# Tile 0 of a four-layer conditional residual block: the sum and the turn made in PSUM, first loads by other queues

### Which function is being tuned?

```python
x = x + einsum('bnh,boh->bno', x, W[subj]) + b[subj]                 # layer 0, 256 x 256
h = relu(x @ W1[lang] + b1[lang])                                    # layer 1, 256 -> 64
s = x + h @ W2[lang] + b2[lang]
x = x + (s - mean(s)) * rsqrt(var(s) + 1e-5) * gamma[lang] + beta[lang]
h = gelu(x @ fc1_w.T + fc1_b)                                        # layer 2, 256 -> 1024
x = x + concat([h @ fc2_w.T + fc2_b, h @ ex_w[exp].T + ex_b[exp]])   # 192 + 64 columns
h = relu(x @ (wi + low-rank terms).T)                                # layer 3, 256 -> 1024
x = x + h @ (wo + low-rank terms).T                                  # 1024 -> 256
```

### What does the change do?

For tile 0 alone, l1b accumulates onto l0's PSUM banks, and the statistics and the centring read the sum there; the x1 copy, the sum s and the x2_tok pass are left out. A new stage x1_feat computes x1 a second time, feature-major, into the bank pair of ln_out; ln_out then adds the centred tile to it by matmuls whose moving operand is diag(1/std), which ScalarE makes. l1a goes ahead of b0. The fc2_0 weight is turned after the first up stage, its low half is made by VectorE in place of GpSimd, and fc1_1 follows one place later. The W1 and fc1_0 loads move from ScalarE's queue to SyncE's, the b1 and b2 rows to GpSimd's. The warming matmuls are 1 and 3 in place of 10, 1 and 7.

```diff
-KEEP_WARM = 10, 1, 7
+KEEP_WARM = 1, 3
...
-            ("w_hi", w0_), ("w_lo", w0_), ("b0", 0), ("l1a", 0), ("w_adapt", 0), ("b_fold", 0), ("h1", 0),
-            ("h1_lo", 0), ("l0", 0), ("x1_copy", 0), ("l1b", 0), ("s", 0), ("bias", 0), ("w_plain", fc1_0), ("w_hi", fc1_0),
-            ("x_in", 1), ("w_plain", fc2_0), ("stats", 0), ("w_hi", fc2_0), ("centre", 0), ("x2_tok", 0), ("w_lo", fc1_0),
-            ("w_lo", fc2_0), ("ln_out", 0), ("x2_hi", 0), ("x2_lo", 0), ("x2", 0), ("x_in_lo", 1)]
+            ("w_hi", w0_), ("w_lo", w0_), ("l1a", 0), ("b0", 0), ("w_adapt", 0), ("b_fold", 0), ("h1", 0),
+            ("h1_lo", 0), ("l0", 0), ("l1b", 0), ("bias", 0), ("w_plain", fc1_0), ("w_hi", fc1_0), ("x1_feat", 0),
+            ("stats", 0), ("centre", 0), ("diag", 0), ("ln_out", 0), ("w_lo", fc1_0), ("x2_hi", 0), ("x_in", 1),
+            ("x2_lo", 0), ("x_in_lo", 1)]
...
-    for at, piece in ((0, fc2_1), (1, fc1_1)):
+    for at, piece in ((0, fc2_0), (1, fc2_1), (2, fc1_1)):
         for name in ("w_plain", "w_hi", "w_lo"):
             put(at, name, piece)
+        if at == 0:
+            put(at, "x2", 0)
...
-BY_POOL = [(0, "fc2_0")]
+BY_POOL = []
...
+                 ("l1a", 0): 2, ("b_fold", 0): 1, ("l0", 0): 3, ("l1b", 0): 3, ("bias", 0): 2, ("ln_out", 0): 1,
+                 ("x_in", 1): 3}
...
-        if name == "w_plain":
+        if stage == ("l0", 0):
+            free = at
+        elif stage == ("l1b", 0):
+            free = PLAN.index(("centre", 0))
+        elif name == "w_plain":
...
+        def s_of(t, i):
+
+            return x_tok[:, t % 2, i, :] if t else pair(("l1b", 0))[:, i * D:(i + 1) * D]
...
+            sp.wait_ge(lang_loaded, 16)
+            lang = [sp.value_load(idx[0:1, B:B + 1], min_val=0, max_val=w1.shape[0] - 1)]
+            w1_loads(sp, lang[0], 0)
             sp.wait_ge(rows_zero, 1)
             b0_loads(sp, subj[0], 0)
-            sp.wait_ge(lang_loaded, 16)
-            lang = [sp.value_load(idx[0:1, B:B + 1], min_val=0, max_val=w1.shape[0] - 1)]
-            b1_load(sp, lang[0], 0)
             adapt_loads(sp, lang[0], 0)
-            b2_loads(sp, lang[0], 0)
+            load_piece(PIECE_NO[(0, "fc1_0")])
             load_x(1)
+            gamma_loads(sp, lang[0], 0)
             load_piece(PIECE_NO[(0, "fc2_0")])
-            gamma_loads(sp, lang[0], 0)
             beta_loads(sp, lang[0], 0)
...
-                                      stop=i % 2 == 1 and k == K - 1)
+                                      stop=arg > 0 and i % 2 == 1 and k == K - 1)
...
-                        mm(dst[:, i * D:(i + 1) * D], h1_hi[:, i * P:(i + 1) * P], w2_both[:], start=i % 2 == 0, stop=False)
+                        mm(dst[:, i * D:(i + 1) * D], h1_hi[:, i * P:(i + 1) * P], w2_both[:],
+                           start=arg > 0 and i % 2 == 0, stop=False)
...
+                elif name == "x1_feat":
+
+                    drained(pe, ("ln_out", 0))
+                    dst = pair(("ln_out", 0))
+                    for c in range(K):
+                        of = slice(c * P, (c + 1) * P)
+                        for k in range(K):
+                            exact(dst[:, c * TOKENS:(c + 1) * TOKENS], w0_hi[:, k, of], w0_lo[:, k, of],
+                                  res_hi[:, 0, k], res_lo[:, 0, k], k == 0, False)
+                elif stage == ("ln_out", 0):
+
+                    for k in range(K):
+                        for i in range(BLK):
+                            pe.wait_ge(centred, i + 1)
+                            pe.wait_ge(diag_ready, i + 1)
+                            last = mm(dst[:, k * TOKENS + i * P:k * TOKENS + (i + 1) * P], x_tok[:, 0, i, k * P:(k + 1) * P],
+                                      rstd_diag[:, i], start=False, stop=i == BLK - 1)
+                        if k == 0:
+                            last.then_inc(half_full, 1)
+                    last.then_inc(pair_full, 1)
                 elif name == "ln_out":
-                    if arg == 0:
-
-                        for n in range(KEEP_WARM[0]):
-                            keep_busy(dst)
...
-            act.wait_ge(lang_loaded, 16)
-            lang = act.value_load(idx[0:1, B:B + 1], min_val=0, max_val=w1.shape[0] - 1)
-            w1_loads(act, lang, 0)
-
-            fc1_first = raw[:, SLOT[(0, "fc1_0")]].rearrange("p (c h) -> p c h", c=CHUNKS // 2)
-            act.dma_start(fc1_first, fc1_w[0:HALF, :].rearrange("(c p) h -> p c h", p=P)).then_inc(raw_loaded[SLOT[(0, "fc1_0")]], 16)
...
+                elif name == "diag":
+                    act.wait_ge(rstd_ready, 1)
+                    for i in range(BLK):
+                        fn(rstd_diag[:, i], ident[:], ACT.Copy, scale=rstd[:, i:i + 1]).then_inc(diag_ready, 1)
...
-                        dve.wait_ge(s_full, 2 * arg + 2 * i // BLK + 1)
-                        v.bn_stats(stats[:, i, :], x_tok[:, arg % 2, i, :]).then_inc(stat_step, 1)
+                        if arg:
+                            dve.wait_ge(s_full, 2 * (arg - 1) + 2 * i // BLK + 1)
+                        else:
+                            wait_bank(dve, ("l1b", 0), 2 * i // BLK)
+                        v.bn_stats(stats[:, i, :], s_of(arg, i)).then_inc(stat_step, 1)
...
-                        v.scalar_tensor_tensor(out=x_tok[:, arg % 2, i, :], in0=x_tok[:, arg % 2, i, :],
+                        v.scalar_tensor_tensor(out=x_tok[:, arg % 2, i, :], in0=s_of(arg, i),
...
+            pool.wait_ge(lang_loaded, 16)
+            lang = pool.value_load(idx[0:1, B:B + 1], min_val=0, max_val=w1.shape[0] - 1)
+            b1_load(pool, lang, 0)
+            pool.wait_ge(rows_zero, 1)
+            b2_loads(pool, lang, 0)
```

More of the change, by code:

```diff
@@ L130 @@
 FIRST_UP = PLAN.index(("up", 0))
-BY_POOL = [(0, "fc2_0")]
+BY_POOL = []
 PROLOGUE_AREA = {("x_in", 0): 0, ("w_fold", 0): 2, ("w_plain", (0, "w0")): 3, ("w_plain", (0, "fc1_0")): 0, ("b0", 0): 1,
-                 ("l1a", 0): 2, ("b_fold", 0): 1, ("l0", 0): 3, ("l1b", 0): 1, ("bias", 0): 2, ("x_in", 1): 3,
-                 ("w_plain", (0, "fc2_0")): 2, ("ln_out", 0): 1}
+                 ("l1a", 0): 2, ("b_fold", 0): 1, ("l0", 0): 3, ("l1b", 0): 3, ("bias", 0): 2, ("ln_out", 0): 1,
+                 ("x_in", 1): 3}
 RELEASED_BY = {"x_in": "x_in_lo", "l1a": "h1", "l0": "x1_copy", "l1b": "s", "ln_out": "x2", "w_fold": "w_fold_lo"}
@@ L244, in build @@
         rstd = sb("rstd", [P, BLK])
+        rstd_diag = sb("rstd_diag", [P, BLK, P])
         res = sb("res", [P, RES_SLOTS, K, TOKENS])
@@ L261, in build @@
         bias_loaded = [sem(f"bias_loaded{b}") for b in range(B)]
-        b0_loaded = [sem(f"b0_loaded{b}") for b in range(B)]
+        b0_loaded, b1_loaded, b2_loaded = ([sem(f"b{n}_loaded{b}") for b in range(B)] for n in range(3))
         rest_loaded = [sem(f"rest_loaded{b}") for b in range(B)]
@@ L307, in build @@
         rstd_ready = sem("rstd_ready")
+        diag_ready = sem("diag_ready")
         x2_full, x2_hi, x2_lo = sem("x2_full"), sem("x2_hi"), sem("x2_lo")
@@ L435, in wait_released @@
             elif name == "l0":
-                pe.wait_ge(x1_copied, 2 * (arg + 1))
+                if arg:
+                    pe.wait_ge(x1_copied, 2 * arg)
+            elif stage == ("l1b", 0):
+                pe.wait_ge(centred, BLK)
             elif name == "l1b":
-                pe.wait_ge(s_full, 2 * (arg + 1))
+                pe.wait_ge(s_full, 2 * arg)
             elif name == "ln_out":
@@ L464, in b1_load @@
             q.dma_start(b0_raw[K:K + 1, b, :].rearrange("r (h a) -> r h a", h=2),
-                        b1[bass.ds(lang, 1)].unsqueeze(1).to_broadcast([1, 2, A])).then_inc(b0_loaded[b], 16)
+                        b1[bass.ds(lang, 1)].unsqueeze(1).to_broadcast([1, 2, A])).then_inc(b1_loaded[b], 16)
         def b2_loads(q, lang, b):
-            q.dma_start(row_raw[A:2 * A:BLOCK, 1, :], b2[bass.ds(lang, 1)].to_broadcast([2, D])).then_inc(rows_loaded[b], 16)
+            q.dma_start(row_raw[A:2 * A:BLOCK, 1, :], b2[bass.ds(lang, 1)].to_broadcast([2, D])).then_inc(b2_loaded[b], 16)
         def beta_loads(q, lang, b):
@@ L696, in _ @@
                 if name == "b0":
-                    pe.wait_ge(b0_loaded[arg], 16 * 2)
+                    pe.wait_ge(b0_loaded[arg], 16)
+                    pe.wait_ge(b1_loaded[arg], 16)
                     turn(dst[:, 0:K + 1], b0_raw[:, arg, :]).then_inc(pair_full, 1)
@@ L715, in _ @@
                     if arg == 0:
-                        for n in range(KEEP_WARM[1]):
+                        for n in range(KEEP_WARM[0]):
                             keep_busy(dst)
@@ L796, in _ @@
                     last.then_inc(pair_full, 1)
+                elif name == "x1_feat":
[16 more added lines that the diff above has]
+                    last.then_inc(pair_full, 1)
                 elif name == "ln_out":
-                    if arg == 0:
-                        for n in range(KEEP_WARM[0]):
-                            keep_busy(dst)
```

(23 more changed lines are left out.)

### What does the profiler show before the change?

The page is one execution under the profiler, slowest core; times in us unless marked ns, Lnnn a source line. Parts: engine busy times, 40 slices in busy tenths (PEclk is TensorE's granted clock), DMA queues, the critical chain, the costliest instruction groups (busy, mean ns, idle before and its releaser), DMA issues.

```text
span 236.1 us, 3384 instructions
## 1 busy us (share of the span) xinstructions
PE 227.5 (96%) x1162; PEld 190.1 (81%) x1162; DVE 137.3 (58%) x224; ACT 112.3 (48%) x180; POOL 34.4 (15%) x30
## 2 busy tenths in 40 slices
PE   7699999999999999999999999999999999999994
PEld 7599798877888898687788888888878888888993
DVE  1449669698758829946867528842734471226222
ACT  2567864685647644236468533255455353222220
POOL 4224102102004440500000000100033421000000
PEclk9999999999999999999999999999999999999999
DMA  4786574446367642110140000000410000003202
GB/s 137 198 299 100 79 106 104 73 66 107 57 96 119 82 73 26 17 15 0 27 65 0 0 4 1 0 0 0 69 22 0 0 0 3 0 0 59 33 0 89
DMA packets 65042, 12.56 MB, mean 53 GB/s; under 512 B 60650, under 2 KB 64578, under 8 KB 65026
## 3 DMA queue, kind: packets, MB, share of 16 engines
q1 hardware_dynamic: 63298, 11.17, 26.2%
q10 hardware_dynamic: 1600, 1.18, 1.9%
q0 software_dynamic: 128, 0.01, 0.0%
HBM read 10.24 MB, written 2.10 MB: 52 GB/s over the span
## 4 chain that ended last, share of the span: by engine, by line
PE 70%; SPq 20%; issue 4%; DMA 3%; DVE 2%; ACT 1%
PE hid_ps L672 10%; PE hid_ps L674 10%; PE hid_ps L673 10%; PE acc L672 8%; PE acc L673 8%; PE acc L674 8%; SPq L580 5%; SPq L559 5%; SPq L528 3%; PE pairs L677 2%; PE acc L873 2%; PE acc L874 2%; PE acc L872 2%; DMA b_raw<-in_L_cond_b_dram 2%; SPq L508 1%
## 5 line engine op out<-in xcount | busy, mean ns | idle before, releaser
L1052 ACT ACTIVATE hid_hi<-hid_ps 128x512 fp32r<-128x512 f32 x32 | 19.1, 598 | 57.1 <-PE hid_ps L674 57.1
L1215 DVE SCALAR_TENSOR_TENSOR hid_lo<-hid_ps,hid_hi 128x512 fp32r<-128x512 f32 x32 | 21.9, 685 | 28.9 <-ACT hid_hi L1052 28.9
L1047 ACT ACTIVATE hid_hi<-hid_ps,bias 128x512 fp32r<-128x512 f32 x32 | 22.0, 688 | 32.1 <-PE hid_ps L674 31.9
L1073 DVE TENSOR_TENSOR hid_lo<-hid,hid_hi 128x512 fp32r<-128x512 f32 x32 | 22.6, 706 | 17.4 <-ACT hid L1050 17.2
L672 PE MATMUL hid_ps<-res_hi,wi_hi 128*128 128x512 f32 x64 | 25.5, 398 | 0.5 <-DVE hid_lo L1215 0.5
L672 PE MATMUL hid_ps<-res_hi,fc_hi 128*128 128x512 f32 x64 | 25.6, 400 | 0.4 <-DVE res_lo L1179 0.3
L672 PE MATMUL acc<-hid_hi,fc_hi 128*128 128x512 f32 x64 | 25.6, 401 | 0.0
L674 PE MATMUL hid_ps<-res_hi,wi_lo 128*128 128x512 f32 x64 | 25.4, 396 | 0.0
L673 PE MATMUL acc<-hid_lo,fc_hi 128*128 128x512 f32 x64 | 25.4, 396 | 0.0
L674 PE MATMUL hid_ps<-res_hi,fc_lo 128*128 128x512 f32 x64 | 25.4, 396 | 0.0
L673 PE MATMUL hid_ps<-res_lo,fc_hi 128*128 128x512 f32 x64 | 25.4, 396 | 0.0
(11 more groups left out here) (161 smaller groups left out, 448.6 us busy)
## 6 DMA issues: line engine op xcount, KB each, us to landing
out_dram<-out_tok SPq DMA_DIRECT2D x24, 64.0 KB, 2.0
raw<-in_L_cond_fc_w_dram SPq DMA_DIRECT2D x2, 512.0 KB, 5.4
raw<-in_L_cond_wi_dram SPq DMA_DIRECT2D x16, 64.0 KB, 2.3
raw<-in_L_cond_wo_dram SPq DMA_DIRECT2D x32, 32.0 KB, 2.0
x_tok<-in_x_dram SPq DMA_DIRECT2D x16, 64.0 KB, 2.3
x_tok<-in_x_dram ACTq DMA_DIRECT2D x1, 512.0 KB, 3.6
raw<-in_L_cond_weight_dram SPq DMA_DIRECT2D x2, 256.0 KB, 3.4
raw<-in_L_cond_fc_w_dram ACTq DMA_DIRECT2D x1, 512.0 KB, 4.2
```

The lines of the kernel that those rows point to most:

```text
L1047: fn(dst, hid_ps[:, arg % 2], ACT.Gelu, bias=bias_fc1(j)).then_inc(hid_hi_s, 1)
L1052: fn(dst, hid_ps[:, arg % 2], ACT.Relu).then_inc(hid_hi_s, 1)
L1073: return v.tensor_tensor(lo, whole, hi.bitcast(F32), ALU.subtract)
L1215: v.scalar_tensor_tensor(out=hid_lo[:, s], in0=hid_ps[:, arg % 2], scalar=0.0, in1=hid_hi[:, s].bitcast(F32), op0=ALU.max, op1=ALU.subtrac ...
```

### How fast was the old version?

| | |
|---|---|
| time, median of 3 (lowest to highest) | 237.87 us (236.86 to 239.31) |
| the profiled execution: time / span | 237.73 / 236.1 us |
| TensorE matmul busy | 227.5 us, 96% |
| VectorE, ScalarE, GpSimd busy | 137.3, 112.3, 34.4 us |
| TensorE busy in 18.64 to 23.89 us | 5.24 of 5.25 us (20 + 14 of its instructions are warming) |
| TensorE busy in 42 to 60 us | 18.00 of 18.00 us |
| granted TensorE clock, every slice | 1.00 |

### Faster or slower?

Run time went up by 0.92%.

The changed kernel takes 239.91 us (median of 22 executions, 238.59 to 242.84) against 237.86 us (22 executions, 236.86 to 239.31) for the kernel before. The ratio is 1.0092, 95% interval 1.0074 to 1.0110: slower by 0.9%; the medians are 2.05 us apart. The span of the profiled execution is 236.6 us in place of 236.1; that execution took 238.67 us, near the shortest of its 22, while the one profiled before took 237.73 us, near its median.

A forecast was written before the change was run, and what follows sets the result against it. The prediction took TensorE to bound nearly the whole kernel, 227.5 us busy of a 236.1 us span. Its terms, 237.87 - 1.2 + 2.0, gave 238.7 us; it forecast 238.4 us, range 236.3 to 240.2.

The forecast's parts named there:

- the sum behind them (238.7): Whole kernel: 237.87 less 1.2 us at the start plus 2.0 us after it, 238.7 us, about 0.3% up.
- The start: Prologue up to the first up matmul: it starts at about 22.75 us against 23.93, a gain of 1.2 us.
- The terms up to the bias and fc1_0 turns: Prologue from 8.75: l1a 1.4, bias turns, fold 1.1, l0 and l1b 3.8, bias and fc1_0 turns 1.1; ends near 16.4.
- The moved turn: After the first up matmul: fc2_0's turn adds 1.0 us, fc2_1's longer wait (1.4 against 0.40) adds 1.0; together 2.0.
- From the first up matmul on it hardly pauses, so only two things count.: TensorE after the prologue: only that matmul's start and the TensorE work and waiting that follow it set the time.
- The rival named in the forecast: Prologue: late row loads on SyncE's queue delay l1b and diagonals up to 2 us, 240.7 us; over 1% slower 0.16.

### Why the prediction came out where it did

The forecast was 238.4 us, within 1%, range 236.3 to 240.2; measured were 239.91 us, slower by 0.92%. The side and the range held, but the sum behind them (238.7) was 1.2 us short, and the time stayed inside the range by 0.3 us only. Since no term stood for the two effects that make most of the loss, that is luck.

- **Main cause of the outcome.** The largest part, about 1.1 of 2.05 us, arises near 108 us. With the new order of the first loads SyncE, which issues one load behind the other almost without a pause from 30 to 105 us, reaches the 32 expert-weight loads of the second batch later (89.2 to 90.9 us in the five profiles with moved loads, 88.5 to 88.8 us in the three without). VectorE waits for the last of them in its fixed order, ahead of tile 2's x2_lo, and TensorE waits for that. With VectorE's turn of those blocks moved two stages later, and nothing else, the changed kernel took 238.72 us (ratio 1.0043 in place of 1.0092). With the first loads put back it took 237.97 us (ratio 1.0034).
- **The second part** is the early balance: the steady part starts 0.81 us sooner and then takes 1.74 us longer to its first down matmul, so that is 0.93 us late. About 0.55 us of it reach the end (spans of 236.65 and 236.1 us with the block turn moved), as the kernel before itself waits at 108 us.
- **The third part, about 0.4 us, lies outside the span**, and its cause is open. The time exceeds the span by 2.00 to 2.11 us in all 47 executions of the changed kernel and of three variants that keep both its computing and most of its loads. It is 1.61 to 1.76 us in all 49 of the kernel before, of the kernel before with the turns or the loads moved alone, and of the changed kernel with the first loads put back.
- **The start.** The step was that the first up matmul moves forward by 1.2 us, to 22.75. It moved by 0.81, to 23.12. The order of TensorE's work was right: l1a began at 8.73 (said: 8.75), the second computing of x1 took 2.88 us (said: 2.85), and the sixteen instructions with the diagonals, the x turn and the warming followed. The terms up to the bias and fc1_0 turns add up to 16.15 us and not to the 16.4 written, while the turns ended near 17.0. What the sum lacked is a wait of 0.66 us ahead of the bias turn. The profile names nothing that ended it; by the code that turn waits for small rows, beta's and the fc biases', so a late row is inferred. Its size differs: 0.66, 0.9, 1.1 and 1.2 us in four profiles with moved loads, nothing with fc1_0 by ScalarE or with the old loads. The gain was too large by 0.4 us.
- **The moved turn.** The step was plus 1.0 us for fc2_0's turn and plus 1.0 for a longer wait, as the planner (the code that assigns the bank pairs) gives fc2_1 the pair that fc2_0 still holds: 2.0 together, measured 1.74. The wait was forecast at 1.4 us and is 1.25. With the moved turns alone on the kernel before, the time rose by 1.45 us and the first down matmul came 1.48 us later. The mechanism was right, and so nearly was the size. The forecast itself, 238.4 us, lies 0.3 us under its own sum, with no reason given.
- **"From the first up matmul on it hardly pauses, so only two things count."** This is the step that failed: it put what follows at nothing beyond the moved turn. It took the steady part for fixed, where the profile of before shows a wait of 0.33 us at 108 us, and 3.51 us that VectorE waits for the expert blocks just before. A wait that small on TensorE means that the chain behind it has no slack, and the change moved the head of that chain. With the loads moved alone on the kernel before, the first up and the first down matmul came no later, and yet three of four executions took 4 to 5 us more; the profile has 2.2 us of waiting near 108 us and 3.4 us at half the clock, from 109.7 to 113.1 us.
- **The rival named in the forecast**, late row loads that push l1b and the diagonals by up to 2 us, had the right part of the change and the wrong place. The diagonals were ready: the sixteen instructions that use them began at 19.87 us, right behind the last x1_feat matmul.
- **Where the trace pair misleads.** The two profiled executions differ by 0.94 us (0.5 in the span), the medians by 2.05. The changed kernel's profile was of one of its shortest executions, in which the wait near 108 us was about 0.15 us. Even there SyncE's lateness sets the loss: VectorE's turn of the blocks and TensorE's first matmul behind it are both 0.56 us later than in the kernel before. That the longer executions wait longer is inferred from the kernels that share the loads (one of them all but fc1_0's), three of which showed it, at 2.2, 2.0 and 1.3 us, and from the fall of the spread from 4.25 to 0.63 us when the order of that one VectorE instruction was changed; none of the changed kernel's own longer executions was profiled. Three of its 22 have a mean granted clock of 0.993 and took 242.16 to 242.84 us, like the two profiled executions with the fall to half the clock (0.992 and 0.993); the other 19 have 0.997 or more, up to 241.31 us.

What stays open is why SyncE gets behind. Single issues that otherwise take 0.3 to 0.6 us take 1.1 and 1.6 us in the profile of before between 16 and 24 us, and 2.5 and 1.8 us in the changed one. First the kernel before, then the changed one, each with the load of wi_0 behind them, which starts 1.04 us later:

```profile
16.65 1.07 SPq L508 DMA_DIRECT2D lb_raw<-_L_cond_common_wo_b_dram  x1
...
18.80 1.62 SPq L507 DMA_DIRECT2D lb_raw<-_L_cond_common_wi_b_dram  x1
...
29.76 4.16 SPq L559 DMA_DIRECT2D raw<-in_L_cond_wi_dram  x8
```

```profile
18.20 2.49 SPq L523 DMA_DIRECT2D lb_raw<-_L_cond_common_wo_b_dram  x1
...
22.93 1.76 SPq L519 DMA_DIRECT2D la_raw<-L_cond_experts_wi_a_dram  x1
...
30.80 4.16 SPq L574 DMA_DIRECT2D raw<-in_L_cond_wi_dram  x8
```

Over what their like take, the long issues in this stretch add up to 2.9 to 3.4 us in the five profiles with moved loads and to 1.2 to 1.7 us in the three without; so the lateness is largely made there. That they wait for room behind the large loads was only argued: with the 512 KB load of fc1_0 on the other queue there were still issues of 2.2 and 1.8 us. Which of the other reordered loads does it was not separated.

The Trainium skill, in "Perfetto Trace Analysis", section "What 'DMA-bound' means", lists as one kind of bound that the issuing engine's track is solid with DMA slices. For the stretch of the expert weight's loads the trace agrees: the 32 loads take SyncE 16.2 us to issue, while each lands 1.5 to 1.8 us after its issue and the DMA share in that stretch is 0.16. The Trainium skill, in "DMA: Bandwidth & Descriptors", section "Issuing engines are not separate DMA queues", says that starting loads from several engines saves only the sequencer's issuing time, "which is usually small relative to the DMA itself". Here a single load takes 0.51 us of issuing against 1.5 us to landing, a third and not a small part. And the issuing times add up while the landings overlap, so for the 32 together it is the issuing that reaches TensorE.

### What carries over to other kernels?

Before moving a load between queues, follow the issuing engine's track to its end and look for the place where a later stage waits for its last load with little slack; a move in the first 10 us can be paid 85 us later. An engine that runs a fixed order should not stand waiting for a load ahead of work that TensorE needs sooner: moving that one turn by two stages took off 1.1 us and brought the spread from 4.25 to 0.63 us. A loss ahead of such a wait is partly hidden by it: of 0.93 us lost early, 0.56 us were left at 108 us. And when one trace and the median disagree, ask which executions the trace shows, and whether time and span differ by the same amount.

### What did the runs show of the hardware?

- The granted TensorE clock fell to half in the middle of a kernel that is otherwise 96% busy: after 2.0 us of idling at 108 us and 1.0 us of work it was 0.50 from 111.3 to 114.7 us. With the loads moved alone it fell to 0.50 at 109.7 us, while TensorE was still in its wait of 2.2 us, and rose at 113.1 us. After idling 1.3 us at the same place, with fc1_0 by ScalarE, it stayed at 1.00. Such a fall cost 1.7 us beyond the wait, so nearly as much again.
- An issue of one small load on SyncE took up to 2.49 us where its like takes 0.56 us, and the time is not regained while the queue has no pauses.
- A 128x128 fp32 matmul with the diagonal as moving operand costs two instructions 0.12 us apart, as the warming matmuls do: sixteen took 1.95 us. Turning and scaling a tile in one step was thus about twice as dear on TensorE as a plain turn of a tile (eight instructions, 1.04 us).
